# Turning the softmax probabilities by transposing transfers instead of by TensorE, in a gated cross-attention layer

## The diff under test

The exponentials stay with queries on partitions. ScalarE now copies the whole row tile to an f16 high half `pq_hi[q]`, VectorE subtracts the whole row tile to a low half `pq_lo[q]` (both padded to 13 x 128 columns), and SyncE issues four transposing transfers per head, in the order high 0, low 0, high 1, low 1, from these tiles into `pt_hi` and `pt_lo`, which have two buffers (`u`). The product with the context waits until all four have landed. The 26 transposes on TensorE, and the small copies and subtractions from PSUM, are gone. VectorE's list for a head begins with the low half of that head's second query tile (L) and ends with the low half of the next head's first (K). Scores have four PSUM banks in place of three. To make room in the on-chip memory, the normalised query tokens are made per batch instead of all ahead.

```diff
-    PE_STEPS = "C0 S4 V C1 D0 C2 S5 S6 D1 C3 D2 C4 S7 D3 C5 D4 N0 N1 C6 D5 N2 D6 N3"
-    ACT_STEPS = "H0 H1 H2 X0 H3 H4 H5 H6 X1 O"
-    DVE_STEPS = "L0 M0 A L1 T4 L2 T5 T6 L3 L4 T7 M1 L5 N0 L6 N1 N2 N3 O"
...
+    PE_STEPS = "S4 S5 S6 V S7 D0 D1 D2 N0 D3 D4 D5 N1 D6 D7 D8 N2 D9 D10 D11 N3 D12"
+    DVE_STEPS = "L T0 R T1 T2 T3 M0 O T4 T5 A T6 T7 M1 K"
...
+            def transposes(b, h, u):
+                n = b * H + h
+                sp.wait_ge(s_pv, n + 1)
+                for q in range(QT):
+                    sp.wait_ge(s_hi, 2 * n + q + 1)
+                    sp.sem_inc(paced_sp, 1)
+                    sp.dma_start_transpose(pt_hi[:, u, q, :, :], pq_hi[q][:, :]).then_inc(pt_ld[u][q], 16)
+                    sp.wait_ge(s_lo1 if q else s_lo0, n + (3 if q else 1))
+                    sp.sem_inc(paced_sp, 1)
+                    sp.dma_start_transpose(pt_lo[:, u, q, :, :], pq_lo[q][:, :]).then_inc(pt_ld[u][q], 16)
...
-                with sp.Fori(1, H // 2) as j:
+                with sp.Fori(0, H // 2 - 1) as j:
                     for u in range(2):
-                        load_rk(b, 2 * j + u, u)
+                        load_rk(b, 2 * j + 2 + u, u)
+                        transposes(b, 2 * j + u, u)
+                for u in range(2):
+                    transposes(b, H - 2 + u, u)
...
-                def tr(h, u, g):
+                def pv(h, u, t):
                     n = b * H + h
...
+                    if t == 0:
                         pe.wait_ge(s_ol, n + 1)
                         pe.wait_ge(rq_guess, 2 * b + 2)
+                        for q in range(QT):
+                            pe.wait_ge(pt_ld[u][q], 16 * (n - u) + 64)
+                        pe.sem_inc(paced_pe, 1)
+                    r = KROWS[t]
+                    m = splits3(pe, O_PS[u].rearrange("p (q c) -> p q c", q=QT), (ctx_hi[0:r, t, :], ctx_lo[0:r, t, :]),
+                                (pt_hi[0:r, u, :, t, :], pt_lo[0:r, u, :, t, :]), start=(t == 0), stop=(t == NKT - 1))
...
+                def p_hi(h, u, q):
                     n = b * H + h
...
+                    act.wait_ge(pt_ld[1 - u][q], 16 * (n + u) + 32)
+                    act.wait_ge(s_exp, 2 * n + q + 3)
+                    act.activation(pq_hi[q][:, 0:KV], SP[u][q][:, :], ACT.Copy).then_inc(s_hi, 1)
...
+                def probabilities(h, u):
+                    for q in range(QT):
+                        exps(h, u, q)
+                        p_hi(h, u, q)
+
+                def head(h, u):
+                    probabilities(h + 1, 1 - u)
+                    ot_hi_of(h, u)
...
-                def p_rest(h, g):
+                def p_lo0(h, u):
                     n = b * H + h
...
+                    dve.wait_ge(s_hi, 2 * n + 1)
+                    dve.tensor_tensor(pq_lo[0][:, 0:KV], SP[u][0][:, :], pq_hi[0][:, 0:KV], ALU.subtract).then_inc(s_lo0, 1)
+
+                def p_lo1(h, u):
+                    n = b * H + h
+                    dve.wait_ge(s_hi, 2 * n + 2)
+                    dve.tensor_tensor(pq_lo[1][:, 0:KV], SP[u][1][:, :], pq_hi[1][:, 0:KV], ALU.subtract).then_inc(s_lo1, 1)
```

More of the change, by code:

```diff
@@ L134, in flamingo_layer @@
         rs_rows = sb("rs_rows", [HG, SQ], F32)
+        rq = sb("rq", [P, QT, H], F32)
+        nrq = sb("nrq", [P, QT, H], F32)
+        mx4 = sb("mx4", [P, QT, 4], F32)
+        mx = sb("mx", [P, QT], F32)
+        nbias = sb("nbias", [P, QT], F32)
+        psum_p = sb("psum_p", [P, 2, QT], F32)
+        rden = sb("rden", [P, QT], F32)
         att = ExitStack()
@@ L223, in flamingo_layer @@
         bank = [top.enter_context(nc.psum_tensor(f"bank{i}", [P, 512], F32)) for i in range(8)]
-        S_BANK, T_BANK, O_BANK, V_BANK = bank[0:3], bank[3:6], bank[6], bank[7]
+        S_BANK, V_BANK = bank[0:4], bank[7]
+        O_PS = [bank[6][:, u * SQ:(u + 1) * SQ] for u in range(2)]
         X_BANK = bank[7]
@@ L243, in flamingo_layer @@
             "prep_chain", "max_chain", "den_chain", "ctx_hi_done"))
-        s_sc, s_scd, s_nb, s_exp, s_tr, s_hi, s_lo, s_pv, s_oh, s_ol, s_vo, s_acc = map(sem, (
-            "score_ps", "score_used", "bias_ready", "exp_done", "pt_ps", "pt_hi_done",
-            "pt_lo_done", "pv_done", "ot_hi_done", "ot_lo_done", "vo_done", "head_added"))
+        s_sc, s_scd, s_nb, s_exp, s_hi, s_lo0, s_lo1, s_pv, s_oh, s_ol, s_vo, s_acc = map(sem, (
+            "score_ps", "score_used", "bias_ready", "exp_done", "p_hi_done", "p_lo0_done",
+            "p_lo1_done", "pv_done", "ot_hi_done", "ot_lo_done", "vo_done", "head_added"))
+        pt_ld = [[sem(f"pt_landed{u}{t}") for t in range(QT)] for u in range(2)]
         f_small, f_w0, f_w1, f_xn, f_tp, f_thi, f_tlo, f_rt, f_rtc, f_lg, f_lgc, f_sel, f_sel2 = map(sem, (
@@ L283, in splits3 @@
             return pe.matmul(ps, lhs[1], rhs[0], start=False, stop=stop)
[L285 to L289, removed]
         def rsqrt(dve, chain, v, y, t):
@@ L425, in _ @@
             pool.memset(upto[:, :, :], 1.0).then_inc(c_done, 1)
-            n = 10
+            for t in range(QT):
+                pool.memset(pq_hi[t][:, KV:KPAD], 0.0).then_inc(c_done, 1)
+                pool.memset(pq_lo[t][:, KV:KPAD], 0.0).then_inc(c_done, 1)
+            n = 10 + 2 * QT
             pool.wait_ge(c_done, n)
@@ L436, in _ @@
                                    ).then_inc(w_split, 1)
[L439 to L467, removed]
@@ L470, in _, with load_weights @@
-            with pool.Fori(0, B) as b:
+            assert KT * F2 % CHUNK == 0 and CHUNK % DM == 0 and CHUNKS % 2 == 0 and 2 * CHUNKS <= H and E == B
+            def load_weights(gate, up, down_w, c, n):
+                k, half = c // 2, c % 2
+                if c < 2 * KT:
+                    src = (up if half else gate)[..., k * P:(k + 1) * P, :]
+                    dst = w_f[:, :]
+                    if len(src.shape) == 3:
+                        src = src.rearrange("a p f -> p (a f)")
+                else:
+                    f = (c - 2 * KT) * (CHUNK // DM)
+                    rows = down_w[..., f * P:f * P + CHUNK // DM * P, :]
+                    dst = w_f[:, :].rearrange("p (f m) -> p f m", m=DM)
+                    src = (rows.rearrange("a (f p) m -> p (a f) m", p=P) if len(rows.shape) == 3 else
+                           rows.rearrange("(f p) m -> p f m", p=P))
+                if not among_first(n, 1):
+                    pool.wait_ge(w_stored, n * 16)
+                pool.dma_start(dst, src).then_inc(w_loaded, 16)
@@ new lines, in split_weights @@
+            def split_weights(e, c, n):
+                pool.wait_ge(w_loaded, (n + 1) * 16)
+                pool.sem_inc(paced_pool, 1)
+                pool.tensor_copy(w_16[:, 0, :], w_f[:, :]).then_inc(w_chain, 1)
+                pool.wait_ge(w_chain, n * 2 + 1)
+                pool.tensor_tensor(w_16[:, 1, :], w_f[:, :], w_16[:, 0, :], ALU.subtract).then_inc(w_chain, 1)
+                pool.wait_ge(w_chain, n * 2 + 2)
+                pool.dma_start(w16_dram[ds(e * P, P), :].rearrange("p (s c) -> p s c", s=2)[
+                    :, :, c * CHUNK:(c + 1) * CHUNK], w_16[:, :, :]).then_inc(w_stored, 16)
@@ L471, in _, with batch @@
+            def batch(b, last=False):
                 chain = Chain(pool, pool_chain, b * POOL_STEPS, carrier=paced_pool)
@@ L486, in _ @@
                 assert chain.n == POOL_STEPS, chain.n
[L487 to L491, removed]
+                w = gate_up[ds(b, 1)]
+                parts = [(b, w[:, :, 0:FF], w[:, :, FF:F2], down[ds(b, 1)])]
+                if last:
+                    parts.append((E, sh_gate, sh_up, sh_down))
+                for i, (e, gate, up, down_w) in enumerate(parts):
+                    for c in range(CHUNKS):
+                        n = (b + i) * CHUNKS + c
+                        load_weights(gate, up, down_w, c, n)
+                        split_weights(e, c, n)
+            batch(0)
+            with pool.Fori(1, B - 1) as b:
+                batch(b)
+            batch(B - 1, last=True)
             pool.wait_ge(f_zero, 16 * NS)
@@ L534, in _, with tokens_t @@
                 m.then_inc(vo_ps, 1)
[L535 to L538, removed]
+            def tokens_t(b):
+                pe.wait_ge(xn_ready, (b + 1) * QT)
+                pe.sem_inc(paced_pe, 1)
                 for k in range(KT):
                     for t in range(QT):
-                        m = pe.transpose(bank[5 + 2 * (b % 2)][:, k * SQ + t * P:k * SQ + (t + 1) * P],
-                                         xn[:, (b * QT + t) % 4, k * P:(k + 1) * P], ident[:, :])
+                        m = pe.transpose(bank[5][:, k * SQ + t * P:k * SQ + (t + 1) * P],
+                                         xn[:, t, k * P:(k + 1) * P], ident[:, :])
                 m.then_inc(xt_ps, 1)
+            pe.wait_ge(vo_s, 1)
+            tokens_t(0)
             pe.wait_ge(c_done, CONSTS)
             pe.wait_ge(vo_s, H // 2)
-            pe.wait_ge(xt_lo_s, B)
             pe.wait_ge(w_split, 6)
@@ L573, in keys @@
```

(125 more changed lines are left out.)

155 lines of the change are left out of this document (69 added, 86 removed).

## The computation

```python
q = rmsnorm((layernorm(x) @ Wq).reshape(B, 256, 16, 128), gq)
k = rmsnorm((ctx @ Wk).reshape(B, 1601, 16, 128), gk)
v = (ctx @ Wv).reshape(B, 1601, 16, 128)
scores = einsum('bqhd,bkhd->bhqk', q, k) * 128 ** -0.5
out = einsum('bhqk,bkhd->bqhd', softmax(scores, -1), v)
x = x + tanh(g_xattn) * (out.reshape(B, 256, 2048) @ Wo)
x = x + tanh(g_ffn) * moe_ffn(layernorm(x))
```

## Where the time went without the edit

| | |
|---|---|
| time, median of 3 runs | 2493.39 us (2493.02 to 2494.09) |
| profiled execution, its own time | 2493.76 us |
| its span in the profile | 2492.2 us |
| mean granted TensorE clock | 0.984 |
| TensorE busy | 2328.5 us (93%) |
| VectorE busy | 1912.6 us (77%) |
| ScalarE busy | 1475.9 us (59%) |
| chain that ended last, by engine | PE 78%, ACT 8%, issue 7%, DVE 5% |
| hardware DMA queue | 146.01 MB, 16.6% of 16 engines |

### One profiled run, no edit

One profiled execution on the slowest core, in us unless ns is written; L12 is line 12 of the kernel. 1 busy time (PEld: TensorE's weight loads), 2 busy tenths in 40 slices (PEclk: granted clock), 3 DMA queues, 4 the chain that ended last, 5 costly groups with the idle time before them and its releaser, 6 DMA issues.

```text
span 2492.2 us, 59203 instructions
## 1 busy us (share of the span) xinstructions
PE 2328.5 (93%) x16437; PEld 1592.9 (64%) x16437; DVE 1912.6 (77%) x5246; ACT 1475.9 (59%) x2608; POOL 324.0 (13%) x590
## 2 busy tenths in 40 slices
PE   4999999999999999999999999999999998999897
PEld 3467755776477756776477756776577756776564
DVE  6778886888788887888788877888688788886433
ACT  3755575556655575556655675557655674555332
POOL 2130003100230013100220013000220012300202
PEclk6999999999999999999999999999999999999998
DMA  5041103210131103210131104210221002324212
GB/s 197 24 132 70 53 1 102 89 61 27 43 117 66 53 1 111 87 66 14 60 113 66 40 1 133 79 65 1 82 104 57 36 24 99 126 90 170 101 56 79
DMA packets 61463, 180.29 MB, mean 72 GB/s; under 512 B 6912, under 2 KB 34704, under 8 KB 60176
## 3 DMA queue, kind: packets, MB, share of 16 engines
q1 hardware_dynamic: 51152, 146.01, 16.6%
q0 software_dynamic: 10176, 32.51, 4.0%
HBM read 153.30 MB, written 25.20 MB: 72 GB/s over the span
## 4 chain that ended last, share of the span: by engine, by line
PE 78%; ACT 8%; issue 7%; DVE 5%; ACTq 1%; DMA 1%; SPq 0%; DVEq 0%
PE bank L281 21%; PE bank L282 19%; PE bank L283 19%; PE bank L692 15%; ACT sp L974 5%; PE bank L620 2%; DVE pt_lo L1283 1%; ACT pt_hi L982 1%; PE bank L646 1%; DVE sp L1258 1%; DMA qp_lo<-in_L_xattn_Wo_dram 1%; DVE ht_lo L1451 1%; PE bank L813 0%; DVE xn L1128 0%; PE bank L557 0%
## 5 line engine op out<-in xcount | busy, mean ns | idle before, releaser
L982 ACT ACTIVATE pt_hi<-bank 128x512 f16<-128x512 f32 (+1 forms) x896 | 505.6, 564 | 633.4 <-PE bank L692 633.0
L1283 DVE TENSOR_TENSOR pt_lo<-bank,pt_hi 128x512 f16<-128x512 f32 (+1 forms) x896 | 580.3, 648 | 171.8 <-ACT pt_hi L982 171.1
L1258 DVE CUSTOM_DVE_ANT_0 sp<-bank,rk_bcast 128x400 f32<-128x400 f32 (+1 forms) x1024 | 563.2, 569 | 37.1 <-PE bank L283 34.8
L692 PE MATMUL bank<-ident,sp 128*128 128x128 f32 (+1 forms) x3328 | 516.4, 275 | 42.2 <-ACT sp L974 42.2
L281 PE MATMUL bank<-pt_hi,ctx_hi 128*128 128x256 f16 (+1 forms) x1664 | 455.5, 274 | 29.2 <-DVE pt_lo L1283 21.9
L974 ACT ACTIVATE sp<-sp,nbias,rq 128x1601 f32<-128x1601 f32 x256 | 438.7, 1714 | 51.6 <-DVE nbias L1276 51.6
L692 PEld LDWEIGHTS bank<-ident,sp 128*128 128x128 f32 (+1 forms) x3328 | 388.2, 141 | 111.7 <-issue 89.1
L283 PE MATMUL bank<-pt_hi,ctx_lo 128*128 128x256 f16 (+1 forms) x1664 | 453.3, 272 | 0.0
L282 PE MATMUL bank<-pt_lo,ctx_hi 128*128 128x256 f16 (+1 forms) x1664 | 453.1, 272 | 0.0
L281 PE MATMUL bank<-ctxt_hi,qp_hi 128*128 128x400 f16 (+1 forms) x1024 | 343.6, 336 | 12.0 <-DVE mx L1258 6.1
L283 PE MATMUL bank<-ctxt_hi,qp_lo 128*128 128x400 f16 (+1 forms) x1024 | 341.7, 334 | 0.0
(11 more groups left out here) (223 smaller groups left out, 3138.1 us busy)
## 6 DMA issues: line engine op xcount, KB each, us to landing
rk_bcast<-keys_inverse_norms SPq DMA_DIRECT2D x128, 800.5 KB, 4.2
split_weights<-xn POOLq DMA_DIRECT2D x54, 256.0 KB, 2.5
w<-split_weights SPq DMA_DIRECT2D x8, 1536.0 KB, 16.1
xn<-_L_ffn_gate_up_proj_dram POOLq DMA_DIRECT2D x32, 256.0 KB, 2.9
ctx_f<-in_ctx_dram SPq DMA_DIRECT2D x8, 768.0 KB
xn<-in_L_ffn_down_proj_dram POOLq DMA_DIRECT2D x16, 256.0 KB, 3.2
sorted_tokens<-zeros SPq DMA_DIRECT2D x23, 128.0 KB, 2.1
xs_in<-sorted_tokens SPq DMA_DIRECT2D x23, 128.0 KB, 2.0
```

Source lines behind the costliest of these rows:

```text
L692: m = pe.transpose(T_BANK[g % 3][0:r, s * SQ + q * P:s * SQ + (q + 1) * P], SP[u][q][:, t * P:t * P + r], ident[:, :])
L982: m = act.activation(pt_hi[0:r, g, w, :], T_BANK[g % 3][0:r, :].rearrange("p (s q) -> p s q", s=2)[:, w, :], ACT.Copy)
L1258: dve.tensor_tensor_reduce(SP[u][q][:, c0:c0 + cn], S_BANK[SCORE_BANK[k]][:, 0:cn], RK[u][:, c0:c0 + cn], 1.0, NEG, ALU.mult, ALU.max, mx4 ...
L1283: m = dve.tensor_tensor(pt_lo[0:r, g, w, :], T_BANK[g % 3][0:r, :].rearrange("p (s q) -> p s q", s=2)[:, w, :], pt_hi[0:r, g, w, :], ALU.s ...
```

## Timing with the edit

New time over old: 1.0294, so slower.

The changed kernel takes 2567.78 us, median of 4 runs (2557.59 to 2573.53), against 2493.2 us before: ratio 1.0294, 95% interval 1.0259 to 1.0329. It is slower by 75 us, where 23 us less were forecast.

A forecast was written before the change was run, and what follows sets the result against it. A loop through VectorE and ScalarE was to bound heads at 12.2 us: 45 us gained in some 112 steady heads, about 24 us given back filling the pipeline, so 2470 us from 2493.2, range 2400 to 2690.

The forecast's parts named there:

- TensorE paces the heads: Heads: TensorE, busy 93%, loses 26 transposes, 4.0 us of 12.7 us a head, needs at most about 9 us.
- A loop sets the pace then: Heads: the loop through VectorE and ScalarE takes 12.2 us; 0.4 us less in some 112 steady heads, 45 us.
- Filling the pipeline: Start of each batch: a longer filling costs 3 us in each of 8, about 24 us back.
- The transfers are just about as long as the period and decide the sign: Transfers in a head: 4 x 416 KB more take 8.7 us, 12.9 us with the load if nothing overlaps.
- The rival that was named: Product waits for transposing transfers of 3 us or more: 128 heads at 1.3 us more, near 2660 us; slower 0.45.

## Afterwards

### Why the prediction was wrong

The forecast was 2470 us, faster; measured were 2568 us against 2493. **The main cause: the transposing transfers land late wherever GpSimd's expert weights move at the same time.** With those weight transfers left out the changed kernel took 2518.7 us, 49 of the 75 us less. The rest, 25 us, is a longer passage from batch to batch that outweighs what the steady heads gain: without the weight transfers 36 us were lost in these passages and behind the last batch, and 12 us won in the heads.

- *TensorE paces the heads, would need at most about 9 us of a head, and will not be the pace any more.* Right in kind. Its share of the chain that ended last went from 78% to 52%, its busy time from 2328.5 to 2075.2 us. In an undisturbed stretch it was busy 63.67 of 80 us, 10.0 us of a head, more than forecast, but still less than the head's 12.55.
- *A loop sets the pace then: bias, exponential, high half, second low half, scalings; 12.2 us in all, 0.4 us less than before.* The mechanism was right: with 1.7 us of VectorE's other low half cut away in each head, the time was 2518.2 us against 2518.7, and VectorE's wait ahead of the second low half rose from 1.8 to 3.4 us. But the sum was added wrong: 3.7 us to the low half, 1.7 to 2.1 for the low half, 4 for eight scalings, 0.9 for the addition and 2 of small steps make 12.3 to 12.7 us, so that by its own terms the gain was anything from 0 to 0.4 us a head. In the order of time of an undisturbed head of the changed kernel (start, length, engine, line):

```profile
231.32 0.21 DVE L1310 TENSOR_SCALAR nbias<-mx,nrq 128x1 f32<-128x1 f32 x1 [0.22 <-DVE mx L1307]
...
231.68 1.72 ACT L996 ACTIVATE sp<-sp,nbias,rq 128x1601 f32<-128x1601 f32 x1 [0.75 <-DVE nbias L1310]
...
233.53 1.54 ACT L1003 ACTIVATE pq_hi<-sp 128x1601 f16<-128x1601 f32 x1
...
235.10 1.83 DVE L1321 TENSOR_TENSOR pq_lo<-sp,pq_hi 128x1601 f16<-128x1601 f32 x1 [1.82 <-ACT pq_hi L1003]
...
236.84 0.57 DVE L1292 CUSTOM_DVE_ANT_0 sp<-bank,rk_bcast 128x401 f32<-128x401 f32 x1
...
243.79 0.21 DVE L1310 TENSOR_SCALAR nbias<-mx,nrq 128x1 f32<-128x1 f32 x1 [0.23 <-DVE mx L1307]
```

  From the bias's end (231.53) to the low half 3.6 us, as forecast (3.7); the low half 1.74 us, as forecast; from the first scaling to the next bias's end (244.00) 7.2 us, where eight scalings, the addition and "about 2 us of small steps" made 6.9. So this head takes 12.5 us, and undisturbed heads 12.55 in the mean, instead of 12.2; and since a head took 12.75 before between the same marks, the gain is 0.2 us and not 0.4. Without the weight transfers all 120 intervals between heads together were 11.7 us shorter than before (1508.5 against 1520.2), not 45.
- *Filling the pipeline costs 3 us per batch, 24 in all.* Too small. Between batches and behind the last the changed kernel lost 36.3 + 13.8 us and won 10.7 us ahead of the first, where it no longer prepares the query tokens of all batches, 39 us in all. What was overlooked is the other end: the product of a batch's last head no longer alternates with its transposes but stands as one block. ScalarE in order of time around it, before the change:

```profile
612.18 0.39 ACT L1001 ACTIVATE ot_hi<-bank 128x256 f16<-128x256 f32 x1 [1.05 <-PE bank L283]
612.89 2.54 ACT L927 ACTIVATE k_sq<-bank 128x512 f32<-128x512 f32 x4 [0.32 <-PE bank L283]
```

  ScalarE at the same place after the change:

```profile
617.01 1.24 ACT L946 ACTIVATE k_sq<-bank 128x512 f32<-128x512 f32 x2 [0.49 <-PE bank L289]
621.86 0.38 ACT L1009 ACTIVATE ot_hi<-bank 128x256 f16<-128x256 f32 x1 [3.60 <-PE bank L289]
622.57 2.54 ACT L946 ACTIVATE k_sq<-bank 128x512 f32<-128x512 f32 x4 [0.33 <-PE bank L289]
```

  Before, the last output was ready as the next batch's key stage began; after, the key stage stops 3.6 us for it. TensorE loses time ahead of this. Its queue in the changed kernel, from the output projection of the last head but one to the key stage:

```profile
608.56 0.28 PE L287 MATMUL bank<-vo_hi,ot_hi 128*128 128x256 f16 x1 [3.81 <-DVE ot_lo L1326]
...
613.92 0.63 PE L289 MATMUL bank<-wk_hi,ctxt_lo 128*128 128x512 f16 x1
```

  It idles 3.81 us, because VectorE makes the low half of that output (`ot_lo`) only after the last head's second low half, and the first matmuls of the key stage then run at the lower clock (0.63 us in place of 0.38). This wait stands at the end of each of the 8 batches (3.8 us in seven, 3.54 in the last), 30 us in all; before, there was none at this place. So the forecast put the cost at the start of a batch, and the traces show most of it at the end. This is read from the two traces; no run put it back alone.
- *The transfers are just about as long as the period and decide the sign.* Right in kind: 12.9 us were forecast for a head's four transposing transfers and its load of inverse norms. In the second half of a batch the engines are busy 0.92 of a 12.55 us head, 11.5 us, and the load alone took 0.17 of 12.75 us before, 2.2 us, so one transposing transfer of 416 KB costs 2.3 us. That fits the period by one us. The step that failed is that the sum had only the heads' own transfers in it. In the first half of each batch GpSimd moves weights through the same engines, 10.9% of their time in that stretch, 1.4 us of a 13.2 us head: by these shares some 12.9 us are needed where the loop has 12.55. (That this is the number of the forecast is chance; the forecast had no weights in it.) These heads took 13.2 us in the mean of the first seven batches. Full engines are not the whole of it: with 14 of 16 loads of inverse norms left out, the engines were busy 0.83 of the time in this stretch, and single transposing transfers still took up to 7.4 us to landing; why is open. The rival that was named, a transfer of 3 us or more in every head with an end near 2660 us, did not come; its weaker form, late only where other transfers come on top, did.
- *The clock was not in the sum.* After a wait of 4.35 us for the transfers the matmuls of 256 columns took 0.42 in place of 0.27 us, TensorE's lower level of 1.2 GHz. The page "TensorE: Matmul & The Clock Gate" of the Trainium skill, section "HAM oscillation — how this bites in real kernels", describes this: waits for transfers between bursts of matmuls bring the clock down. The trace agrees, with a granted clock of 0.90 in such a stretch against 1.00 before. Unread matmuls ahead of the wait brought it to 0.95 and the time to 2542.2 us, 26 us less; without weight transfers the same matmuls changed nothing in the time (2517.1 against 2518.7 us). The lost clock is thus about half of what lateness costs, and follows from it.
- *Rivals.* The transfers alone do not set the undisturbed heads: with 14 of 16 loads of inverse norms left out, the engines were busy only 0.68 of the time there and the heads got no shorter. Nor does GpSimd's arithmetic make the stretched heads: with it kept and the transfers of its weights left out the first halves of the batches fell from 850.5 to 808.1 us.
- *What was luck.* The measured 2568 us lies inside the range of 2400 to 2690 us, but the range was held by a slow transfer in every head, which did not come.

### What to carry to other kernels

When work moves from an engine to transfers, add up the transfer engines' time in each stretch with everything else that moves there, background streams too, and compare it with the new period: here 11.5 us in 12.55 cost little and 12.9 cost 49 us of 2568. A sum below the period is no promise: a second stream made single transfers late with the engines busy only 0.83 of the time. An engine taken out of the bottleneck gives only the distance to the next loop (0.2 us of 4.0 us removed in a head), and it now idles in waits that can cost it its clock. When a pipeline's stage gets deeper, look at both ends of each batch, not only at the fill: here the wait stood at the end.

### What the runs showed of the hardware

- A transposing transfer of 128 x 1664 f16 (416 KB) from on-chip memory to on-chip memory took 2.3 us of all 16 engines, about 185 GB/s, and 4.6 us to landing. The page "Advanced Engine Details and Errata" of the Trainium skill, section "X-Bar Transpose (TRN2)", expects 350 to 400 GB/s; the measurement decides, and it is about half.
- Earlier data can go with a lower clock. With 14 of 16 loads of inverse norms left out, the granted clock between 505 and 585 us was 0.91 against 0.96, though TensorE was busy a little more (64.94 against 63.67 of 80 us). Its idle time came in one wait of 1.9 us with short ones right behind it, in place of 1.3 us ahead of the product and about 0.5 us ahead of the scores.
- The length of the last wait alone does not tell which clock follows. In the changed kernel a wait of 1.31 us ahead of a product (at 514.45 us) was followed by matmuls of 0.42 us, and one of 1.52 us ahead of the next head's (at 527.23 us) by matmuls of 0.27.
- ScalarE's copy of 1601 f32 columns to f16 took 1.54 us, 0.18 us less than the exponential with its sum over the same columns (1.72 us).
